# Expert tiles of a two-layer mixture of experts: which engine makes x's high half and the scale row, and a last chunk of 128 rows

**Profile.** The page is one execution under the profiler, slowest core; times in us unless marked ns, Lnnn a source line. Parts: engine busy times, 40 slices in busy tenths (PEclk is TensorE's granted clock), DMA queues, the critical chain, the costliest instruction groups (busy, mean ns, idle before and its releaser), DMA issues. The chain is left out here.

```text
span 2411.9 us, 36418 instructions
## 1 busy us (share of the span) xinstructions
PE 2251.7 (93%) x12746; PEld 1821.6 (76%) x12746; DVE 1632.3 (68%) x3035; ACT 1305.9 (54%) x2356; POOL 1126.1 (47%) x662
## 2 busy tenths in 40 slices
PE   7989999985999979999997989999999999958997
PEld 3368999984888868998896667777777777736776
DVE  6777888868888865446665865466456545558996
ACT  4476777724655545344434554646456464535664
POOL 0458999921333323343364455454545545303443
PEclk9899999997999999999999999999999999988999
DMA  4593371219522221000001000000000001046332
GB/s 136 228 362 95 108 287 63 84 63 298 151 36 35 36 64 37 1 1 1 1 1 55 25 1 20 25 1 21 1 25 1 20 9 36 1 128 201 50 50 38
DMA packets 109655, 168.46 MB, mean 70 GB/s; under 512 B 31266, under 2 KB 78498, under 8 KB 107428
## 3 DMA queue, kind: packets, MB, share of 16 engines
q1 hardware_dynamic: 94500, 145.35, 17.4%
q0 software_dynamic: 14976, 20.78, 5.3%
HBM read 118.57 MB, written 47.60 MB: 69 GB/s over the span
## 5 line engine op out<-in xcount | busy, mean ns | idle before, releaser
L704 POOL TENSOR_TENSOR mb_dbx<-mb_ud,mb_bb 128x1024 f32<-128x1024 f32 x128 | 302.4, 2367 | 76.5 <-DVE mb_h L552 35.4
L552 DVE TENSOR_TENSOR_SCAN mb_h<-ps,mb_dbx 128x1024 f32<-128x1024 f32 x128 | 292.2, 2289 | 58.7 <-ACT ps L665 46.1
L2248 DVE CUSTOM_DVE_ANT_0 ps<-ps,a_mask 128x1024 f32<-128x1024 f32 (+7 forms) x256 | 194.7, 762 | 170.2 <-PE ps L2466 169.3
L2368 ACT ACTIVATE a_eT<-ps 128x512 f32<-128x512 f32 x288 | 171.3, 595 | 245.2 <-PE ps L2477 243.5
L2487 PE MATMUL ps<-a_eT,a_v 128*128 128x512 f32 x576 | 296.6, 597 | 4.9 <-ACT a_eT L2368 4.8
L2324 POOL TENSOR_TENSOR a_e<-a_e,a_rc 128x1024 f32<-128x1024 f32 (+5 forms) x144 | 188.7, 1318 | 233.5 <-DVE a_rc L2238 233.0
L847 PE MATMUL ps<-mb_dg,mb_hts 128*128 128x128 f32 x2048 | 251.7, 276 | 5.8 <-DMA mb_dg<-mb_ddiag 5.4
L847 PEld LDWEIGHTS ps<-mb_dg,mb_hts 128*128 128x128 f32 x2048 | 240.4, 193 | 7.5 <-DMA mb_dg<-mb_ddiag 5.6
L1992 POOL TENSOR_TENSOR a_elo<-a_e,a_ehi 128x1024 fp32r<-128x1024 f32 x48 | 117.6, 2450 | 207.1 <-PE ps L1776 107.0
L2352 ACT ACTIVATE a_e<-ps,a_nb 128x1024 f32<-128x1024 f32 (+5 forms) x192 | 156.1, 813 | 66.8 <-DVE a_nb L2248 61.6
L1239 PE MATMUL ps<-e_wd,e_work 128*128 (+1 forms) x780 | 189.3, 385 | 1.9 <-ACT e_work L1139 1.9
(11 more groups left out here) (410 smaller groups left out, 5882.1 us busy)
## 6 DMA issues: line engine op xcount, KB each, us to landing
mb_bb<-mb_db_rows SPq DMA_DIRECT2D x16, 1024.0 KB, 10.3
mb_dg<-mb_ddiag SPq DMA_DIRECT2D x15, 1024.0 KB, 12.0
e_wg<-in_g SPq DMA_DIRECT2D x8, 688.0 KB, 9.9
e_wu<-in_u SPq DMA_DIRECT2D x8, 688.0 KB, 11.2
e_wd<-in_d SPq DMA_DIRECT2D x8, 640.0 KB, 10.0
mb_ddiag<-mb_dbx SPq DMA_DIRECT2D x8, 512.0 KB, 3.7
mb_xz<-mb_dxa SPq DMA_DIRECT2D x8, 512.0 KB, 3.6
e_rows<-raw SPq DMA_DIRECT2D x2, 2048.0 KB, 8.7
```

What stands on the lines that cost most here:

```text
L552: dve.tensor_tensor_scan(h[:, at % 2, :], pair(at % 2), dbx[:, at % 2, :], 0.0, ALU.mult, ALU.add).then_inc(s_h, 1)
L704: pool.tensor_tensor(dbx[:, at % 2, :], ud[:, kk % 2, 0, :], bb[:, n, :], ALU.mult).then_inc(s_dbx, 1)
L2248: dve.tensor_tensor_reduce(pair(n, (i + 1) * P), pair(n, (i + 1) * P), mask[:, L - (i + 1) * P:L], -SCALE, 3e38, ALU.add, ALU.min, nb[:, q ...
L2368: act.activation(eT[:, k % ER, :], ps[:, bank[what, u, i, h], :], ACT.Copy).then_inc(s["eT"], 1)
```

**Timings so far.**

| what | value |
|---|---|
| median of 3 runs | 2411.78 us (2411.39 to 2412.22) |
| the profiled execution's own time, the span of its trace | 2411.9 us |
| tiles of the first layer | 581 to 875 us, one every 7.60 us (Silu at 706.15 and 713.75) |
| there, busy of 294.00 us | PE 291.90, DVE 240.96, ACT 176.09, POOL 94.66 |
| tiles of the second layer | 2181 to 2394 us, one every 5.46 us (Silu at 2250.52 and 2255.98) |
| there, busy of 213.00 us | PE 211.80, DVE 189.96, ACT 131.88, POOL 93.99 |
| one high piece on ScalarE, one low piece on VectorE, first layer | 0.48 us, 0.51 us |
| granted clock in both | 0.99 of full speed |

**Reference program.**

```python
top_v, top_i = jax.lax.top_k(xf @ router_w.T, 2)
probs = jax.nn.softmax(top_v, axis=-1)
combine = jnp.sum(jax.nn.one_hot(top_i, E) * probs[..., None], axis=1)
g = jnp.einsum('th,efh->etf', xf, gate_w)
u = jnp.einsum('th,efh->etf', xf, up_w)
y = jnp.einsum('etf,ehf->eth', jax.nn.silu(g) * u, down_w)
x = x + gb * jnp.einsum('te,eth->th', combine, y)
```

**Modification.** The high half of x is copied out of PSUM by ScalarE (`high_x`), between the second and third high piece of the next tile's weights, and VectorE only subtracts (`low_x`). The selection of the row weights (`weigh`) comes at the end of VectorE's turn for a tile. The scale row of the output is made by GpSimd in two operations (`gain`) instead of one on VectorE. In the first layer the hidden product and the down weights are filled with zeros to six chunks of 128 rows, by a memset on VectorE and one on GpSimd that the first down weights' last load waits for. Some semaphores are shared or dropped, with the same waits.

```diff
-        FCH = [(c * P, min(P, F - c * P)) for c in range(-(-F // P))]
-        NF = len(FCH)
+        NF = -(-F // P)
+        FW = NF * P
...
-        hid = sb("hid", [P, 2 * F + 2 * D])
+        hid = sb("hid", [P, F + FW + 2 * D])
...
-        sg, hh, yo = c([F]), c([F]), c([2, D])
+        sg, hh, yo = c([F]), c([FW]), c([2, D])
...
                 if FULL < NF:
+                    sp.wait_ge(s_zero, 1)
...
+            own = Own(pool, s_gain)
+            if FULL < NF:
+                pool.memset(wd[:, :, FULL, :], 0.0).then_inc(s_zero, 1)
...
+            def gain(i):
+                own(pool.tensor_tensor(yo[:, i % 2, :], gbd[:, :], isb[:, i:i + 1].to_broadcast([P, D]), ALU.mult))
+                own.mark(pool.tensor_tensor(yo[:, i % 2, :], yo[:, i % 2, :], mod[:, 0, GB * D:(GB + 1) * D], ALU.add))
+
             for i in range(RING):
                 gather(i)
             pool.wait_ge(s_acc, 16)
+            pool.wait_ge(s_ws, 1)
+            gain(0)
             for i in range(S):
                 if i + RING < S:
                     pool.wait_ge(s_xtp, i + 1)
                     pool.wait_ge(s_ws, i + 1)
                     gather(i + RING)
-                pool.wait_ge(s_ys, i + 1)
                 if i > 0:
                     pool.wait_ge(s_add, 16 * i)
+                if i + 1 < S:
+                    gain(i + 1)
+                pool.wait_ge(s_ys, i + 1)
                 pool.indirect_dma_start(acc[:, :], bass.IndirectOffsetOnAxis(ap=ids[:, i:i + 1], axis=0),
                                         yo[:, i % 2, :], None, compute_op=ALU.add).then_inc(s_add, 16)
...
+            def high_x(i):
+                act.wait_ge(s_xtp, i + 1)
+                if i >= 2:
+                    act.wait_ge(s_used, (i - 1) * NP)
+                act.activation(xT[HI][:, i % 2, :], ps[:, 7, 0:D], ACT.Copy).then_inc(s_xhi, 1)
+
             act.wait_ge(s_id, 1)
             act.wait_ge(s_acc, 16)
             for n in range(SLOTS):
                 high(n, 0)
+            high_x(0)
...
                 if i + 1 < S:
                     e = act.value_load(texp[0:1, i + 1:i + 2], min_val=0, max_val=EXP - 1)
-                    for n in range((i + 1) * NP, (i + 1) * NP + min(SLOTS, NP)):
+                    soon = range((i + 1) * NP, (i + 1) * NP + min(SLOTS, NP))
+                    for n in soon[:2]:
+                        high(n, e)
+                    high_x(i + 1)
+                    for n in soon[2:]:
                         high(n, e)
...
-                for c, (f0, n) in enumerate(FCH):
+                for c in range(NF):
                     a, col = (0, c) if c < HALF else (1, c - HALF)
-                    tr = pe.transpose(ps[0:n, 4 + a, col * P:(col + 1) * P], hh[:, f0:f0 + n], ident[:, :])
+                    tr = pe.transpose(ps[:, 4 + a, col * P:(col + 1) * P], hh[:, c * P:(c + 1) * P], ident[:, :])
...
             def down(i, e):
                 pe.wait_ge(s_hts, i + 1)
                 if i > 0:
                     pe.wait_ge(s_ys, i)
-                for c, (f0, n) in enumerate(FCH):
-                    mm = pe.matmul(ps[:, 6, 0:D], hT[0:n, i % 2, c * P:(c + 1) * P],
-                                   wd[0:n, ds(e), c, :].rearrange("p a n -> p (a n)"), start=(c == 0), stop=(c == NF - 1))
+                for c in range(NF):
+                    mm = pe.matmul(ps[:, 6, 0:D], hT[:, i % 2, c * P:(c + 1) * P],
+                                   wd[:, ds(e), c, :].rearrange("p a n -> p (a n)"), start=(c == 0), stop=(c == NF - 1))
                 mm.then_inc(s_y, 1)
...
-            def take_x(i):
-                dve.wait_ge(s_xtp, i + 1)
-                if i >= 2:
-                    dve.wait_ge(s_used, (i - 1) * NP)
-                own(dve.tensor_copy(xT[HI][:, i % 2, :], ps[:, 7, 0:D]))
+            def low_x(i):
+                dve.wait_ge(s_xhi, i + 1)
                 dve.tensor_tensor(xT[LO][:, i % 2, :], ps[:, 7, 0:D], xT[HI][:, i % 2, :].bitcast(F32), ALU.subtract).then_inc(s_xts, 1)
+
+            def weigh(i):
...
                 dve.wait_ge(s_xin[i % RING], 16 * (i // RING + 1))
                 if i > 0:
                     dve.wait_ge(s_ws, i)
...
                 dve.tensor_reduce(wcol[:, i:i + 1], wsel[:, :], AX_X, ALU.add).then_inc(s_ws, 1)
 
             def take_y(i):
-                if i >= 2:
-                    dve.wait_ge(s_add, 16 * (i - 1))
-                own(dve.scalar_tensor_tensor(yo[:, i % 2, :], gbd[:, :], isb[:, i:i + 1], mod[:, 0, GB * D:(GB + 1) * D],
-                                             ALU.mult, ALU.add))
+                dve.wait_ge(s_gain, 2 * i + 2)
                 dve.wait_ge(s_y, i + 1)
...
-                dve.tensor_tensor(hh.rearrange("p (a n) -> p a n", a=FB), sg.rearrange("p (a n) -> p a n", a=FB),
+                dve.tensor_tensor(hh[:, 0:F].rearrange("p (a n) -> p a n", a=FB), sg.rearrange("p (a n) -> p a n", a=FB),
                                   ps[:, 2:2 + FB, 0:FN], ALU.mult).then_inc(s_h, 1)
...
+            if FW > F:
+                own.mark(dve.memset(hh[:, F:FW], 0.0))
+            own.wait()
             for n in range(SLOTS):
                 low(n, 0)
-            take_x(0)
+            low_x(0)
+            weigh(0)
...
                 hidden(i)
                 if i + 1 < S:
-                    take_x(i + 1)
+                    low_x(i + 1)
                     for n in soon[NP // 2 - 1:]:
                         low(n, e)
                 if i > 0:
                     take_y(i - 1)
+                if i + 1 < S:
+                    weigh(i + 1)
...
```

More of the change, by code:

```diff
@@ L894, in spread @@
     return ap.rearrange("p (d a) -> p d a", a=1).to_broadcast([p, d, n])
-MOE_SEMS = ("in", "acc", "rows", "pad", "own", "nrm", "xn", "wt", "cols", "modT", "res", "tr", "xT", "lg", "lgT",
-            "bt", "exd", "ex", "m", "rank", "oht", "v0", "ohs", "id", "ids", "texp", "xtp", "xts", "ws",
-            "sg", "h", "thp", "hts", "y", "ys", "high", "low", "used",
+MOE_SEMS = ("in", "acc", "rows", "own", "nrm", "done", "wt", "cols", "modT", "tr", "xT", "lg", "lgT",
+            "bt", "top", "ex", "rank", "oht", "v0", "ohs", "id", "ids", "texp", "xtp", "xts", "ws",
+            "sg", "h", "thp", "hts", "y", "ys", "high", "low", "used", "zero", "xhi", "gain",
             *(f"w{e}" for e in range(EXP)))
@@ L979, in moe @@
         acc = out if out is not None else nc.dram_tensor(f"e{layer}_acc", [ROWS + P, D], F32, kind="Internal").ap()
-        s_in, s_acc, s_rows, s_pad = sem("in"), sem("acc"), sem("rows"), sem("pad")
+        s_in, s_acc, s_rows = sem("in"), sem("acc"), sem("rows")
         s_w = [sem(f"w{e}") for e in range(EXP)]
-        s_own, s_nrm, s_xn, s_wt = sem("own"), sem("nrm"), sem("xn"), sem("wt")
-        s_cols, s_modT, s_res = sem("cols"), sem("modT"), sem("res")
+        s_own, s_nrm, s_wt = sem("own"), sem("nrm"), sem("wt")
+        s_xn, s_res = (sem("done"), None) if hs is None else (None, sem("done"))
+        s_cols, s_modT = sem("cols"), sem("modT")
         s_tr, s_xT, s_lg, s_lgT, s_bt = sem("tr"), sem("xT"), sem("lg"), sem("lgT"), sem("bt")
-        s_exd, s_ex, s_m, s_rank = sem("exd"), sem("ex"), sem("m"), sem("rank")
+        s_top, s_ex, s_rank = sem("top"), sem("ex"), sem("rank")
         s_oht, s_v0, s_ohs, s_id, s_ids, s_texp = sem("oht"), sem("v0"), sem("ohs"), sem("id"), sem("ids"), sem("texp")
@@ L991, in moe @@
         s_high, s_low, s_used = sem("high"), sem("low"), sem("used")
+        s_zero, s_xhi, s_gain = sem("zero"), sem("xhi"), sem("gain")
         block = ctx.enter_context(nc.Block())
@@ L1102, in _ @@
             act.activation(lgT[:, (NG - 1) % 2, :], ps[0:EXP, 4 + (NG - 1) % 2, :], ACT.Copy).then_inc(s_lgT, 1)
-            act.wait_ge(s_exd, 1)
+            act.wait_ge(s_top, 1)
             act.activation(ex[:, :], ex[:, :], ACT.Exp).then_inc(s_ex, 1)
@@ L1189, in _ @@
             back(NG - 1)
-            pe.wait_ge(s_m, 1)
+            pe.wait_ge(s_top, 2)
             mf = m[:, :, :].rearrange("p a b -> p (a b)")
@@ L1315, in _ @@
                     own(dve.scalar_tensor_tensor(lg, hot[:, 0, :, :], -3e38, lg, ALU.mult, ALU.add))
-            dve.tensor_tensor(ex[:, :], top[:, 1, :], top[:, 0, :], ALU.subtract).then_inc(s_exd, 1)
-            dve.tensor_tensor(m[:, :, :], hot[:, 0, :, :], hot[:, 1, :, :], ALU.add).then_inc(s_m, 1)
+            dve.tensor_tensor(ex[:, :], top[:, 1, :], top[:, 0, :], ALU.subtract).then_inc(s_top, 1)
+            dve.tensor_tensor(m[:, :, :], hot[:, 0, :, :], hot[:, 1, :, :], ALU.add).then_inc(s_top, 1)
             dve.wait_ge(s_ex, 1)
```

**After the run.** The edit cost 0.73% of the run time.

The changed kernel takes 2429.52 us (median of 5 runs, 2428.63 to 2433.01) against 2412.22 us before in the same session. The ratio is 1.0073, 95% interval 1.0063 to 1.0084: 17 us slower, where 24.5 us less was forecast.

The account below looks back on a forecast made before the run. TensorE, all but full in both expert stages, was taken as the bound, with GpSimd a near limit in the second. Savings of 14.4 us (first layer) and 10.1 us (second) gave 24.5 us less: 2387.3 us, range 2378 to 2398.

Parts of the forecast that it names:

- a near limit: Second layer: GpSimd's scatter to landing 3.8 us, two operations of 0.62 us and waits make 5.1 to 5.2 us.
- the tile of 5.18: Second layer: the tile against which GpSimd's 5.1 to 5.2 us was set; 5.46 us before, about 0.28 us freed.
- the strongest way to the other side: Second layer: GpSimd's operations slowed beside VectorE to 1.2 us, loop 6.2, 29 us lost, whole about 2426; chance of slower 0.04.
- 14.4 us of gain in the first: First layer, 39 tiles: 0.37 us a tile kept from closing TensorE's gaps about the 48-row loads.
- The second layer's gain: Second layer: TensorE's 0.36 us wait for the second low half closes; 0.26 us a tile kept, 10.1 us.
- the sum: Whole kernel: 14.4 us from the first layer and 10.1 from the second, 24.5 us less, 2387.3 us.
- the two gaps of 0.33 us: First layer: TensorE loads nothing for 0.33 us before and again behind the two 48-row loads; 128 rows should close both.
- 0.54 us freed: First layer: both gaps close, the two loads take the others' full pitch, so about 0.54 us a tile is freed.
- the 0.17 us of the sum: First layer: ScalarE's x copy delays the hidden product to near 709.65, so hidden transposes wait about 0.17 us.
- the zero fill ahead of the weight loads: Ahead of the first layer's tiles: it is far from the first tile and costs nothing.

**Why the prediction was wrong.**

The forecast was 24.5 us less, and the measured change is 17 us more. **The main cause is the move of the scale row to GpSimd.** With the row alone put back on VectorE, and all else changed, the kernel took 2398.8 us instead of 2429.5, faster than before by a ratio of 0.9943 (0.9927 to 0.9960). So the direction was lost on one of the four parts of the change (the others are ScalarE's copy of x, the later row weights and the fill to 128 rows). Between the profiled executions of these two kernels lie 37.9 us: 27.0 in the second layer's tiles and the scatters behind them, 10.8 in the first layer's tiles.

**The step that failed: GpSimd as "a near limit" of 5.1 to 5.2 us in the second layer.** The prediction saw the loop (scatter to landing 3.8 us, then two operations of the row, then the next scatter) but sized the operations at 0.62 us each, with next to nothing for hand-overs, and so found it just below the tile of 5.18. Measured, one turn was 3.79 + 0.08 + 0.66 + 0.08 + 1.07 + 0.17 = 5.85 us, and the tile 5.84. Two terms were too small.

- *The loop even without disturbance.* With the row alone moved, the operations took about 0.7 and 0.73 us, and the loop closed at 5.52 us: already above both the tile before (5.50) and the one hoped for. The second operation has two full inputs; 0.62 us was read from another operation. The hand-overs behind landing, between the operations and ahead of the scatter are 0.3 us together.
- *The two engines hold each other up.* In the changed kernel the two operations took 759 and 991 ns on average, with single ones up to 1.2 us, because they fall beside VectorE's subtraction of one SBUF tensor from another. When that subtraction read one operand from PSUM (old values, so that the right low halves were left out; shapes, counts and waits stayed), they took 612 and 738 ns, the tile fell from 5.84 to 5.44 us and the whole from 2429.5 to 2417.0 us, with the order unchanged. When the order alone was changed, so that the row was made while the scatter lands, the tile fell only to 5.64 us, since the overlap became worse: VectorE's low piece took 1140 ns, against 685 before and 842 in the changed kernel. With both the tile was 5.40 us and the whole 2408.2 us.

So the second layer's loss has two causes that feed each other, the place of the row in the scatter loop and the mutual hold. The prediction did name them as the strongest way to the other side, with operations of 1.2 us each, a loop of 6.2 us and 2426 us; it gave a slower kernel 4 in 100. That this lies 3.5 us from the measured 2429.5 is luck: it had 29 us lost in the second layer, where it was 17.8, and kept 14.4 us of gain in the first, which did not come. The row alone in the otherwise unchanged kernel costs 6 us only: there the timeline has its operations beside a product and a copy of VectorE that read PSUM, and they took 0.7 us each. In the changed kernel they stand beside the subtraction. The Trainium skill, "SBUF — State Buffer", section "SBUF: two separate sides", says that VectorE and GpSimd share a pair of ports under an exclusive lock, that a VectorE operation with two SBUF inputs takes it against a GpSimd operation that reads SBUF, and that whichever starts first keeps it for the whole instruction while "the other fully blocks". The trace agrees: 612 ns became up to 1187 beside such an operation, both sides grew, in one turn GpSimd's operation ended 0.61 us after the VectorE piece beside it, and one operand in PSUM took it away while the order was unchanged.

**A term that was left out: the tail.** The loop is still behind when the last tile's Silu runs: four scatters are issued after it instead of three. From the last Silu to the last scatter's issue it was 15.5 us instead of 10.4. With the 12.65 us of the tiles that is the whole loss of the second layer.

**The second layer's gain was right where it could show.** The prediction had 5.18 us for a tile without the wait for the low pieces. That wait fell from 13.2 to 0.3 us in the stage, and with the row on VectorE many tiles took 5.20 us (mean 5.29, against 5.50). In the profiled executions that is 8.1 us of the second layer, where the sum had 10.1; the medians do not show it, since the fill alone took 2401.3 us and the kernel with ScalarE's copy and the later weights as well 2398.8, with intervals that overlap.

**First layer: right that the two gaps of 0.33 us belong to the 48 rows, too high in what is freed and kept.** The sum had 0.54 us freed and 0.37 us kept a tile. Filled to 128 rows and nothing else, the tile fell from 7.61 to 7.25 us, by 0.35: up to the first hidden load 0.50 us are freed, and 0.15 are given back behind it. The sum took both pauses as wholly lost. But behind the second one the first two hidden loads had taken 0.20 us together, and in the usual pace they take 0.36. The Trainium skill, "TensorEngine Tiling (Array Packing)", section "Tiling Modes", lists modes of 128, 64 and 32 rows and says that changing the mode drains the engine. If a load of 48 rows runs in another mode than one of 128, that rule sets it off on both sides, and the trace agrees: 0.33 us ahead and 0.33 behind in every tile, neither with 128 rows. The load of the sixth transpose, which had 48 columns but 128 rows, had no pause before it. ScalarE's copy of x does delay the hidden product, as forecast, but costs less than the 0.17 us of the sum: with fill and copy, but the row on VectorE, the steady tile was 7.30 us, 0.05 above the fill alone. In the changed kernel it was 7.56. There GpSimd's row runs beside the low piece that stands ahead of the hidden product (0.76 us for 0.51), and TensorE waited 9.1 us for that product between 620 and 860 us, against 0.2 with the row on VectorE; no run takes this hold away in the first layer alone, so this last step is read from the trace and not shown by an experiment. The first layer thus kept 0.05 us a tile instead of 0.37, and its first step lost 3 us (9.79 us between the first two Silus, 6.83 before), part of it at a lowered clock.

**Right as far as can be seen:** the zero fill ahead of the weight loads was to cost nothing. The first Silu came at 583.8 to 587.9 us in the six kernels with the fill, at 585.1 before and at 584.7 with the row alone moved. Kernels that are the same up to there differ by as much, so a cost of a few us would not show.

**What to carry to other kernels.**

When work moves to an engine that is idle half of the time, write down the loop that it joins, from one issue to the next, with every hand-over, and compare it with the tile that the change hopes for, not with the old one. Price a GpSimd operation by one with the same number of full SBUF inputs, and look at what VectorE runs at that moment: where both worked on two SBUF tensors, GpSimd's operation got up to twice as long and VectorE's up to 1.7 times. Change a part at a time: here one part of four turned a gain of 13.6 us into a loss of 17, and alone it looked like a loss of only 6.

**What the runs showed of the hardware.**

- GpSimd's product of a 128x256 row with a broadcast column took 0.61 us alone and up to 1.19 us beside VectorE's subtraction of two SBUF tensors. Made right behind a scatter's issue, where about 0.55 us of its record lie within that of the issue, it was 1660 ns on average beside that subtraction, and 1186 with one VectorE operand in PSUM. The VectorE piece of 512 columns went from 685 to 1140 ns in that order and was 678 ns with the PSUM operand.
- An indirect scatter of 128 rows landed 3.8 us after its issue, in the kernel before, and 3.79 and 3.86 us after in the turns of the chain.
- TensorE's granted clock fell to its lower level (1.2 of 2.4 GHz) for a while in the first layer's second tile in the changed kernel. Just ahead, at a clock of 1.00, TensorE had waited 2.53 us for the hidden product; from 589 to 592 us the clock was 0.55 of full speed where it was 1.00 before, and the six hidden loads took 1.03 us where they took 0.60. With the row back on VectorE the wait was 2.53 us too, but the clock stayed at 1.00 and the first step took 7.43 us. In the profiled executions of all four kernels that have both the row on GpSimd and ScalarE's copy that step took 9.8 us. Why the clock fell in the one and not in the other is not settled. The stretch in the kernel before and then in the one after (stretch, its length, busy us and count of PE, PEld, DVE, ACT and POOL, granted clock, DMA share, GB/s):

```profile
589.00:592.00 3.00, 2.98 (x20) 2.74 (x21) 2.51 (x8) 2.18 (x6) 0.00 (x0) 1.00 1.03 394
```

```profile
589.00:592.00 3.00, 2.84 (x12) 2.84 (x13) 1.53 (x6) 1.30 (x3) 0.00 (x0) 0.55 1.07 378
```
